# A layer with attention and a ternary feed-forward network on eight cores: where proj's weights lie, where plain weight quarters are copied, and the order of products at a layer's start

### Which function is being tuned?

```python
xn = layernorm(x)                                  # x: 16 x 2048 x 1024
qkv = xn @ Wqkv.T + bqkv                           # 16 heads of 64, attention over the 16 rows of a column
attn = softmax(mask + scale * q @ k.T) @ v
a = attn @ Wproj.T + bproj                         # "proj"
h = silu((xn @ w1.T) * w1s) * ((xn @ w2.T) * w2s)  # 1024 -> 4096
h = gelu((h @ h1.T) * h1s)                         # 4096 -> 4096, layer 0 of the kernel
h = gelu((h @ h2.T) * h2s)                         # 4096 -> 4096, layer 1
out = x + a + (h @ w3.T) * w3s                     # 4096 -> 1024, layer 2
```

### What was edited?

Two of the three parts concern DMA, the third the order of work.

- proj is done in pairs 8 and 9 of layer 0 instead of 8 to 11. Only its first weight unit passes through `raw`; the other three are loaded into the tile zK, which held the values v, once the last value product is done. The sixteen proj products stand between, before and behind the products of the two pairs, and VectorE's and SyncE's parts of proj follow them.
- In tile 0, `store_blocks` stores only the four sums of a gate unit. The three plain quarters are copied from DRAM to DRAM by `quarters`, on GpSimd's queue, three after each pair of layers 0 and 1 of tile 0. The slot of a gate unit is free when its sums and products are done. VectorE makes the sums one unit earlier.
- At the start of each layer M7 stands between M1 and M2, and the sums that it needs (S3, T3) are made earlier, and no longer wait for the "21" outputs; the scores stand third in the pair, with the value products right behind them; one copy of the next tile's layer norm moves ahead of a copy on ScalarE.

```diff
@@ -36,7 +36,7 @@
-PROJ_AT = (8, 9, 10, 11)
+PROJ_AT = (8, 9)
...
     for g in range(PAIRS[L]):
         out += [("L", L, g, a) for a in QUARTER]
-        if L == 0 and g in PROJ_AT:
-            out.append(("pj", PROJ_AT.index(g)))
+        if L == 0 and g == PROJ_AT[0]:
+            out.append(("pj", 0))
...
-        return [(0, "M1"), (0, "M2"), (0, "M6"), (0, "M7"), (0, "M5"), (1, "M1"), (0, "M3"), (0, "M4")]
+        return [(0, "M1"), (0, "M7"), (0, "M2"), (0, "M6"), (0, "M5"), (1, "M1"), (0, "M3"), (0, "M4")]
...
-WS_AT = {"S1": 1, "S3": 2, "S2": 3, "S4": 4}
-WS_SLOT = {"S1": 3, "S2": 2, "S3": 0, "S4": 1}
+WS_AT = {"S3": 1, "S1": 2, "S2": 3, "S4": 4}
+WS_SLOT = {"S1": 3, "S2": 0, "S3": 2, "S4": 1}
...
+    wpj = zt[K_][:, 0:6144].rearrange("p (u c) -> p u c", c=2048)
...
                 elif kind == "b":
                     j, two = divmod(i, 2)
                     g.wait_ge(p_u2 if two else p_u1, 4 * (j + 1))
-                    g.wait_ge(sw[i % 4], 112 * (i // 4 + 1))
+                    g.wait_ge(d_wc, 4 * (i + 1))
                 elif kind == "c":
                     s, w, m = BLOCKS[4 * i + 3]
                     g.wait_ge(p_s, s_at(t, s, w, m))
                 elif kind == "pj":
-                    g.wait_ge(p_pj, 16 * t + 4 * (i + 1))
+                    g.wait_ge(p_pj, 16 * t + 4)
...
+            def quarters(i):
+
+                j, w = divmod(i, 2)
+                for m, q in (("M1", 0), ("M2", 1), ("M4", 3)):
+                    n = BLOCK_AT[4 + j, w, m]
+                    g.dma_start(out=wc_d[n // 4, :, 512 * (n % 4):512 * (n % 4 + 1)],
+                                in_=wts[U_B + i, :, 512 * q:512 * (q + 1)]).then_inc(wq, 16)
...
-                        g.wait_ge(sw[i], 112 * 8)
+                        g.wait_ge(sw[i], 64 * 8)
+                    g.wait_ge(wq, 16 * 96)
                 g.dma_start(out=raw[:, n % NRAW, :], in_=source(u)).then_inc(wl[n % NRAW], 16)
+                if t == 0 and u[0] == "L" and u[1] < 2 and u[3] == "A22":
+                    quarters(16 * u[1] + u[2])
+                if u[0] == "pj":
+                    g.wait_ge(p_av, GBASE[t] + ngr(t))
+                    for i in range(3):
+                        g.dma_start(out=wpj[:, i, :], in_=wts[U_PJ + 1 + i, :, :]).then_inc(kl[i], 16)
...
             def store_blocks(u):
                 j, w = divmod(u, 2)
                 s.wait_ge(d_wc, 4 * (u + 1))
-                sl = slot_of(0, ("b", u))
-                for m, src in (("M1", raw[:, sl, 0:512]), ("M2", raw[:, sl, 512:1024]),
-                               ("M4", raw[:, sl, 1536:2048]), ("M5", wsum[:, u % 4, 0:512]),
-                               ("M6", wsum[:, u % 4, 512:1024]), ("M7", wsum[:, u % 4, 1024:1536]),
-                               ("M3", wsum[:, u % 4, 1536:2048])):
+                for i, m in enumerate(("M5", "M6", "M7", "M3")):
                     n = BLOCK_AT[4 + j, w, m]
-                    s.dma_start(out=wc_d[n // 4, :, 512 * (n % 4):512 * (n % 4 + 1)], in_=src).then_inc(sw[u % 4], 16)
+                    s.dma_start(out=wc_d[n // 4, :, 512 * (n % 4):512 * (n % 4 + 1)],
+                                in_=wsum[:, u % 4, 512 * i:512 * (i + 1)]).then_inc(sw[u % 4], 16)
...
-            def first_two(t, L):
+            def first_three(t, L):
 
                 w1 = weights(t, L, 0, "M1")
                 bank_free(t, L, 0, "M1")
@@ -647,19 +659,23 @@
                     pe.wait_ge(d_h0, 64 * t + 60)
                 else:
                     pe.wait_ge(a_g, g_at(t, L - 1, 14, "21"))
-                most = 15
-                chain(t, L, 0, "M1", w1, 0, most)
+                chain(t, L, 0, "M1", w1, 0, 15)
                 w2 = weights(t, L, 0, "M2")
                 bank_free(t, L, 0, "M2")
-                chain(t, L, 0, "M2", w2, 0, most)
-                if L == 0:
-                    pe.wait_ge(d_h0, 64 * t + 64)
-                else:
+                chain(t, L, 0, "M2", w2, 0, 15)
+                if L:
                     pe.wait_ge(a_g, g_at(t, L - 1, 15, "11"))
-                chain(t, L, 0, "M1", w1, most, 16).then_inc(p_m, 1)
+                elif t:
+                    pe.wait_ge(d_h0, h_at(t, 15, "11"))
+                else:
+                    pe.wait_ge(d_h0, 61)
+                chain(t, L, 0, "M1", w1, 15, 16).then_inc(p_m, 1)
+                product(t, L, 0, "M7")
                 if L:
                     pe.wait_ge(a_g, g_at(t, L - 1, 15, "21"))
-                chain(t, L, 0, "M2", w2, most, 16).then_inc(p_m, 1)
+                else:
+                    pe.wait_ge(d_h0, 64 * t + 64)
+                chain(t, L, 0, "M2", w2, 15, 16).then_inc(p_m, 1)
...
             def proj(t, n):
                 oc, h = divmod(n, 2)
                 Th = TOKS[t] // 2
-                u = ("pj", oc // 2)
-                if n % 4 == 0:
-                    pe.wait_ge(*loaded(t, u))
+                w = raw[:, slot_of(t, ("pj", 0)), :] if n < 4 else wpj[:, n // 4 - 1, :]
+                if n == 0:
+                    pe.wait_ge(*loaded(t, ("pj", 0)))
+                elif n % 4 == 0:
+                    pe.wait_ge(kl[n // 4 - 1], 16 * (t + 1))
                 if n == 0:
                     pe.wait_ge(d_ao, 2 * (GBASE[t] + ngr(t)))
                 if n >= 4:
                     pe.wait_ge(d_pj, 16 * t + n - 3)
                 for k in range(CH):
                     mm = pe.matmul(out=PS[:, 4 + n % 4, 0:Th],
-                                   lhsT=raw[:, slot_of(t, u), k * 256 + (oc % 2) * P:k * 256 + (oc % 2 + 1) * P],
+                                   lhsT=w[:, k * 256 + (oc % 2) * P:k * 256 + (oc % 2 + 1) * P],
                                    rhs=zw[H_][:, k, h * Th:(h + 1) * Th],
                                    start=(k == 0), stop=(k == CH - 1))
                 mm.then_inc(p_pj, 1)
...
                             if L == 0:
-                                if i == (2 if g == 0 else 0) and g < ng:
+                                if i == (3 if g == 0 else 2) and g < ng:
                                     scores(t, g)
-                                if i == 3 and 1 <= g <= ng:
+                                if i == 2 and 1 <= g <= ng:
                                     attend(t, g - 1)
-                                if g in PROJ_AT and i in (1, 2, 4, 5):
-                                    proj(t, 4 * PROJ_AT.index(g) + (1, 2, 4, 5).index(i))
+                                if g in PROJ_AT and i:
+                                    proj(t, 8 * PROJ_AT.index(g) + i - 1)
+                                if g in PROJ_AT and i == 6:
+                                    proj(t, 8 * PROJ_AT.index(g) + 6)
                             product(t, L, p, m)
+                            if L == 0 and g in PROJ_AT and i == 6:
+                                proj(t, 8 * PROJ_AT.index(g) + 7)
...
+                    if t == 0:
+                        v.wait_ge(sw[WS_SLOT[name]], 64 * 8)
+                    elif name == "S3":
+                        v.wait_ge(d_h0, h_at(t, 15, "22"))
+                    elif name == "S2":
+                        v.wait_ge(d_h0, h_at(t, 15, "21"))
...
+                    v.wait_ge(d_h0, h_at(t, hi - 1, "12") if t and name != "T4" else 64 * t + 4 * hi)
...
-                    v.wait_ge(a_g, g_at(t, L - 1, hi - 1, "21"))
+                    v.wait_ge(a_g, g_at(t, L - 1, hi - 1, "21" if name == "T4" else "12"))
...
                         input_sum(t, 0, ("T1", "T2", "T3")[j - 11], 1)
                     elif j == 14:
                         input_sum(t, 0, "T1", 2)
-                    elif j == 15:
                         input_sum(t, 0, "T2", 2)
                         input_sum(t, 0, "T3", 2)
+                    elif j == 15:
+                        weight_sum(t, 0, 0, "S3")
                         weight_sum(t, 0, 0, "S1")
                     gate(t, j, "12")
+                input_sum(t, 0, "T1", 3)
+                input_sum(t, 0, "T3", 3)
                 step_21(t, 19, 0)
                 step_21(t, 19, 1)
                 gate(t, 15, "21")
-                input_sum(t, 0, "T1", 3)
                 input_sum(t, 0, "T2", 3)
-                weight_sum(t, 0, 0, "S3")
                 weight_sum(t, 0, 0, "S2")
-                input_sum(t, 0, "T3", 3)
                 weight_sum(t, 0, 0, "S4")
...
                 for i in range(32):
-                    block_sums(i)
+                    for u in ((0, 1) if i == 0 else (29, 30) if i == 28 else (i + 2,) if i == 29 else (i + 1,)):
+                        if u < 32 and i < 30:
+                            block_sums(u)
+                    if i == 31:
+                        weight_sum(t, 0, 0, "S3")
                     direct_gate(t, i, 0)
                     direct_gate(t, i, 1)
                     if i in (12, 14, 16):
@@ -1150,11 +1175,10 @@
                     elif i in (28, 29, 30):
                         input_sum(t, 0, ("T1", "T2", "T3")[i - 28], 2)
```

(96 more changed lines are left out.)

### Where does the old version spend its time?

One profiled execution on the slowest core, in us unless ns is written; L12 is line 12 of the kernel. 1 busy time (PEld: TensorE's weight loads), 2 busy tenths in 40 slices (PEclk: granted clock), 3 DMA queues, 4 the chain that ended last, 5 costly groups with the idle time before them and its releaser, 6 DMA issues.

```text
span 5009.6 us, 83281 instructions; the slowest of 8 cores (4990.1 to 5009.6 us)
## 1 busy us (share of the span) xinstructions
PE 4826.8 (96%) x29392; PEld 2692.5 (54%) x29392; DVE 2431.8 (49%) x3285; ACT 1414.1 (28%) x2451; POOL 565.4 (11%) x1074
## 2 busy tenths in 40 slices
PE   8889999999999999999999999999999999989999
PEld 4445556555545555555555555555555555545555
DVE  5455343556734335567343355673433556734334
ACT  4122122155311221553112215531121254311121
POOL 1011011111000111111011111110011111101110
PEclk9999999999999999999999999999999999999999
DMA  8987666766565557665665575656655755555556
GB/s 167 207 152 127 128 110 118 155 158 185 103 127 116 109 108 154 156 182 98 131 120 108 102 163 153 179 102 130 119 102 113 166 152 173 102 135 106 112 107 135
DMA packets 212801, 672.41 MB, mean 134 GB/s; under 512 B 23856, under 2 KB 52656, under 8 KB 212400
## 3 DMA queue, kind: packets, MB, share of 16 engines
q0 software_dynamic: 152320, 553.72, 54.5%
q1 hardware_dynamic: 59936, 113.27, 8.4%
q10 hardware_dynamic: 144, 0.09, 0.0%
HBM read 1040.27 MB, written 62.91 MB: 220 GB/s over the span
## 4 chain that ended last, share of the span: by engine, by line
PE 87%; DMA 5%; SPq 3%; issue 2%; DVE 2%; ACT 0%; DVEq 0%; POOL 0%; POOLq 0%; ACTq 0%
PE PS L637 64%; PE PS L555 16%; DMA raw<-wts 5%; SPq L403 3%; PE PS L726 3%; PE PS L484 2%; DVE wsum L926 1%; PE PS L582 1%; DMA wc<-wsum 0%; PE PS L466 0%; PE PS L708 0%; DVE zD L946 0%; PE PS L688 0%; DVE zA L946 0%; POOL raw L351 0%
## 5 line engine op out<-in xcount | busy, mean ns | idle before, releaser
L351 POOL DMA_DIRECT2D raw<-wts x832 | 441.8, 534 | 3847.1 <-PE PS L637 3183.3
L961 DVE TENSOR_TENSOR Vb<-PS,Vb 128x416 f32<-128x416 f32 (+1 forms) x180 | 105.3, 585 | 1236.0 <-ACT Vb L1403 1210.4
L926 DVE TENSOR_TENSOR wsum<-raw 128x2048 bf16<-128x2048 bf16 x360 | 424.1, 1219 | 84.0 <-DMA raw<-wts 65.3
L555 PE MATMUL PS<-zG,raw 128*128 128x416 bf16 (+1 forms) x2208 | 421.7, 339 | 0.0
L555 PE MATMUL PS<-zJ,raw 128*128 128x416 bf16 (+1 forms) x1856 | 365.6, 339 | 0.3 <-ACT zK L1288 0.2
L1403 ACT ACTIVATE Vb<-PS 128x416 f32<-128x416 f32 (+1 forms) x180 | 92.2, 512 | 893.5 <-PE PS L637 887.4
L555 PEld LDWEIGHTS PS<-zG,raw 128*128 128x128 bf16 x2208 | 216.1, 98 | 171.8
L637 PE MATMUL PS<-zA,wsum 128*128 128x416 bf16 (+1 forms) x1600 | 293.3, 336 | 6.8 <-DVE wsum L926 3.5
L637 PE MATMUL PS<-zD,wsum 128*128 128x416 bf16 (+1 forms) x1600 | 295.0, 338 | 3.1 <-DVE zH L946 3.0
L637 PE MATMUL PS<-zC,wsum 128*128 128x416 bf16 (+1 forms) x1600 | 293.4, 336 | 1.8 <-DVE Ub L968 1.4
L637 PE MATMUL PS<-zG,raw 128*128 128x416 bf16 (+1 forms) x1600 | 294.2, 336 | 0.0
(11 more groups left out here) (189 smaller groups left out, 7037.3 us busy)
## 6 DMA issues: line engine op xcount, KB each, us to landing
raw<-wts POOLq DMA_DIRECT2D x832, 512.0 KB, 8.9
raw<-wc POOLq DMA_DIRECT2D x224, 512.0 KB, 4.5
wc<-wsum SPq DMA_DIRECT2D x128, 128.0 KB, 9.2
wc<-raw SPq DMA_DIRECT2D x96, 128.0 KB, 8.0
zK<-x SPq DMA_DIRECT2D x24, 512.0 KB, 8.7
smb<-xf SPq DMA_DIRECT2D x16, 416.0 KB, 5.6
t<-xf SPq DMA_DIRECT2D x16, 416.0 KB, 5.3
part<-smb SPq DMA_DIRECT2D x16, 416.0 KB, 3.0
```

Source lines behind the costliest of these rows:

```text
L351: g.dma_start(out=raw[:, n % NRAW, :], in_=source(u)).then_inc(wl[n % NRAW], 16)
L555: mm = pe.matmul(out=PS[:, bank, 0:Th], lhsT=wt[:, k * P:(k + 1) * P], rhs=rhs, start=(m in OPENS and k == 0), stop=(k == 3), skip_group_c ...
L926: v.tensor_tensor(out=wsum[:, WS_SLOT[name], :], in0=a, in1=b, op=op).then_inc(d_ws, 1)
L961: v.tensor_tensor(out=Vb[:, 0:Th], in0=PS[:, 3, 0:Th], in1=Vb[:, 0:Th], op=ALU.add).then_inc(d_22, 1)
```

### How long did it take before?

| what | value |
|---|---|
| time, median of 3 runs | 5366.0 us (5023.66 to 5789.48) |
| profiled execution, its own time | 5011.1 us |
| its span, slowest core (2) | 5009.6 us; the cores 4990.1 to 5009.6 us |
| TensorE (PE) busy | 4826.8 us, 96% of the span |
| VectorE (DVE), ScalarE (ACT), GpSimd (POOL) busy | 2431.8, 1414.1 and 565.4 us |
| granted TensorE clock, mean of the eight cores | 0.986 to 0.988 |
| DMA | 672.41 MB, mean 134 GB/s |

### Did it help?

The edit saved 3.0% of the run time.

| | before | after |
|---|---|---|
| all timed runs, median | 5194.83 us (5018.46 to 5789.48, 4 runs) | 5254.05 us (4868.84 to 5754.19, 4 runs) |
| ratio, after to before | | 0.970, 95% interval 0.9658 to 0.9742 |
| profiled execution, its own time | 5011.1 us | 4872.1 us |
| its span, slowest core | 5009.6 us | 4870.5 us |

A forecast was written before the change was run, and what follows sets the result against it. TensorE, busy 96% of the span, was taken as the bound, so gains come from its idle time and lower clock: 92 + 34 + 12 + 10 = 148 us off 5011 gives 4863 us, 4832 to 4930 in 8 of 10 cases.

The forecast's parts named there:

- waits for a slot that comes free only when the pair before has ended: Layer 0, proj pairs: TensorE waits fifteen times, three a tile, for a proj unit's slot; together 75.8 us.
- Proj, 92 us: Proj pairs of layer 0: 92 of 97 us of waits and slower products behind them go.
- The slower products behind each stop: Proj pairs: products behind each wait run slower, about 1.4 us each time, or 21 us.
- The 5 us that the prediction kept for a late residual or load: Proj pairs: 5 of the 97 us stay, for a residual or a load that comes late.
- Tile 0's gate products, 34 us: Gate products of tile 0: 34 us gained of 40 us lost to idle time and lower clock.
- That a slot no longer waits for stores to land: Gate products of tile 0: three of seven stores leave, and a slot no longer waits for stores; within 34 us.
- the DMA engines then keep up: Gate products of tile 0: the DMA engines, full at share 1.04, should keep up with fewer stores.
- The copies move to layers with a DMA share near 0.7, which have room: Layers that take the copies: DMA share near 0.7 leaves room; no cost was counted.
- Tile 0's start of layer 0, 12 us: Layer 0's start in tile 0: 15.8 us of 41 idle, 9.5 one wait for a load; 12 us gained.
- The other starts, 10 us: Starts of layers: M7 hides part of the other waits for weight sums; 10 us with the clock behind them.
- The rival of the prediction: Every tile: late units, crowding copies and a late VectorE bring 15 us waits; near 4935 us, within 2%, chance 0.11.

### Why the prediction missed the measured median, and which of its terms held

**The main cause.** The kernel is 3.0% faster (0.970, 0.9658 to 0.9742) because TensorE no longer stops fifteen times for a proj weight unit: those waits were 75.8 us, with 30 us of slower products behind them, and 6.5 us are left, in one wait. With the proj part alone on the kernel before the profiled execution took 4910.3 us, 100.8 less than 5011.1; with the proj part alone taken out of the changed kernel it took 4960.0, 87.9 more than 4872.1. Of the 139.0 us between 5011.1 and 4872.1 that is 63 to 73%. Both are differences of single executions.

**Why the stops were there.** The prediction took them for waits for a slot that comes free only when the pair before has ended. That is shown: with the same four units in the same slots, and only the four proj products of each pair moved from behind its first product to behind its third, the waits fell from 75.8 to 7.2 us and the kernel took 4915.9 us (ratio 0.9804, 0.9784 to 0.9823). It needed neither the room in zK nor fewer bytes: a unit lands 6 to 10 us after the pair before has ended, and it was due 2.6 to 2.8 us after it, then 7.6 to 8.4. The move to zK gains 5.6 us over that in one pair of profiled executions, which is not told apart from nothing.

**The step that failed: from the profile to the forecast time.** The prediction added up 148 us, took them from the profiled execution's 5011 and gave 4863 us, 4832 to 4930. The profiled execution of the change took 4872.1 us, 9 off. But the median of all timed runs is 5254.05 us (4868.84 to 5754.19), far outside the range. The runs of the kernel before had lain between 5023.66 and 5789.48 us with a median of 5366.0, so the profiled execution was below all of them; the range was worked out from durations in that one trace and left out a spread (766 us) that is five times the gain. What the sum forecasts is the difference between two profiled executions, and that was measured at 139.0 us. A median of a few runs of a kernel whose runs lie that far apart can't be forecast from it, and the range should have had room for the spread that was known.

**Term by term.**
- Proj, 92 us: 100.8 when done alone, 87.9 when taken out last. By the medians of the cores the stretch from the first proj product to layer 1 gives 93.1 us in the change, 83.0 in tiles 1 to 4 and 10.1 in tile 0; with proj alone tile 0 gives 19.6. The slower products behind each stop were counted at 1.4 us, read from one stop, and that was too low: over the fifteen stops of that core they cost 1.3 to 2.9 us each, 30.2 in all, so the stops cost 106 us, not 97. In tile 1, for one, eight products take 2.93 us and not 1.57, and the sixteen behind them 4.29 and not 2.98:

```profile
1455.61 2.93 PE L726 MATMUL PS<-zH,raw 128*128 128x416 bf16 x8 [5.01 <-DMA raw<-wts]
1458.34 4.29 PE L637 MATMUL PS<-zF,wsum 128*128 128x416 bf16 x16
```

- The 5 us that the prediction kept for a late residual or load were too few: in tile 0 there are three such stops, of 6.5, 4.0 and 7.1 us on the slowest core, in tiles 1 to 4 none. With the proj part alone two were left there, of 2.7 and 8.3 us.
- Tile 0's gate products, 34 us: 32.0 by the medians of the cores (205.8 to 173.8), 28.6 between the slowest ones. That a slot no longer waits for stores to land holds for `raw` alone, and that the DMA engines then keep up was not so: their share is 1.01 after, as it was 1.04, and the four sums still have to land before VectorE may write their slots of `wsum` again. It waits 23.4 us for that in this stage, which TensorE sees as 9.4 us for gate outputs.
- "The copies move to layers with a DMA share near 0.7, which have room": this was the wrong step inside the sum. With the plain quarters stored out of `raw` again in the changed kernel, layers 0 to 2 of tile 0 got 23.2 us shorter (725.2 to 702.0, medians of the cores), while the gate products got 39.5 longer. So more than half of what the copies free they take back later, and the net is 16 us (17.7 by the kernel's time); it was counted as 34. The share in layer 0 rose from 0.68 to 0.93 and in layer 1 from 0.61 to 0.90; with six copies a pair in layer 1 it was 1.00, and layers 1 and 2 took 413.2 us, not 379.2. The prediction put no price on a copy.
- Tile 0's start of layer 0, 12 us: between the slowest cores nothing was gained. 9.50 us of waiting for a load and 5.81 for a sum became one wait of 12.22 for the gate outputs. VectorE came late to them because the weight sum that was moved ahead of them waited 16.30 us for stores of sums to land. By the medians the way from there to proj is 1.8 us shorter, and with the old order of work put back in the changed kernel tile 0 as a whole is 6.5 us shorter, so in tile 0 the new order gained nothing and seems to cost time.
- The other starts, 10 us: with the old order of work put back the kernel took 16.5 us more (4888.6). Tiles 1 to 4 give 4 to 8 us each on the slowest core, and 16 us together by the medians of before and after; there the wait of 2.99 us for the sum of M6's weights has become one of 0.92 for `Ub`, and the gate products take 1.9 us longer for the sums that were moved into them.
- The rival of the prediction (new waits of 15 us in every tile, 4935 us) came true in tile 0 alone, by the two causes it named: the copies, and VectorE, which waits in order for a residual of proj.

By the medians the sum is 93 us for proj, 16 for the other starts and 29 for the rest of tile 0 (205.8 + 174.2 + 374.0 less 173.8 + 172.4 + 379.2), 138 us, where the prediction had 92, 10 and 46, 148 us. That the total came so near is in part luck: the starts gave 6 more than their term, tile 0 gave 17 less, and in proj's own term slower products that were counted too low stand against new stops in tile 0.

**The clock.** Of 139.1 us 48.6 are TensorE's own busy time, and nearly all of them lie where stops went: 27.7 between the first proj product and layer 1 in tiles 1 to 4, 11.0 between layer 0's start and proj there, 8.4 in tile 0's gate products. Behind a stop of 7.49 us the granted clock is 0.50 in the microsecond in which the stop ends, the lower of its two levels (1.2 of 2.4 GHz); behind the 6.48 us stop eight products take 2.72 us, not 1.46. The Trainium skill, page "TensorE: Matmul & The Clock Gate", section "What's actually happening", calls the lower clock the default and says that "activity releases the throttle"; the trace agrees, with 0.50 behind a stop and 1.00 in the stretch from 300 to 436 us, of whose 136 us TensorE is busy 131.8.

### What carries over to other kernels?

When an engine waits for a load into a slot of a ring, read two times ahead of anything else: when the slot is given free, and how long after that the load lands. If the first use can be put behind work that is ready, that distance is bought with one line, and without a byte of memory: here it gave 95 of the 101 us that the whole proj part gave. Look also for what the other engines do in order: a sum that is made early can be a loss, if it waits for a store and stands ahead of an output that is wanted. Traffic that is moved out of a full stage is not free where it lands: price it by the DMA share it adds there, and spread it: against the kernel that stored the quarters, three copies a pair over two layers made tile 0's layers 23 us longer, and six a pair in one layer 33 us.

### What did the runs show of the hardware?

**A copy in DRAM costs more than its bytes.** In 280 us of layer 1 the copies (three a pair) raise the DMA share from 0.61 to 0.90, and what is moved only from 114 to 136 GB/s. A pair of tile 0 takes 18.2 us, so a copy that writes 128 KB adds about 0.29 x 18.2 / 3 = 1.8 us of all sixteen engines, while a weight unit of 512 KB takes at most 0.61 x 18.2 / 4 = 2.8 us: a quarter of the bytes for nearly two thirds of the time. The packets in the same 280 us split it. Those of the copies (1 KB) take 163 ns each and 0.21 of the engines' time, those of the weight loads (4 KB) take 390 ns each, and 348 without the copies. So a copy itself costs 1.3 us, nearly half of a weight unit's 2.8, and the rest is that it slows the loads beside it. SyncE's loads get longer too. Issues and their median time to landing, in the 140 us around tile 0's proj products: first the kernel after (from 380 us), then the changed kernel with the stores put back, so without copies (from 407 us):

```profile
raw<-wts POOLq DMA_DIRECT2D x21, 512.0 KB, 15.7
wc<-wts POOLq DMA_DIRECT2D x15, 128.0 KB, 17.9
smb<-xf SPq DMA_DIRECT2D x4, 384.0 KB, 8.5
t<-xf SPq DMA_DIRECT2D x4, 384.0 KB, 10.4
```

```profile
raw<-wts POOLq DMA_DIRECT2D x25, 512.0 KB, 12.9
smb<-xf SPq DMA_DIRECT2D x4, 384.0 KB, 5.3
t<-xf SPq DMA_DIRECT2D x4, 384.0 KB, 8.0
```

The Trainium skill, page "DMA: Bandwidth & Descriptors", section "Rules for kernel authors", says that queues of different engines all run on the same sixteen DMA engines and interleave. The trace agrees: the copies stand in GpSimd's queue, and SyncE's loads of residuals take 8.5 and 10.4 us with them and 5.3 and 8.0 without.

**A late load holds up more than its reader.** VectorE takes its instructions in order, as the 16.30 us ahead of two gate outputs showed. In its timeline of the kernel after two residuals are late as well:

```profile
493.54 1.14 DVE L1071 SCALAR_TENSOR_TENSOR t<-PS,vecs_sb,t 128x384 f32<-128x384 f32 x2 [10.47 <-DMA t<-xf]
...
513.38 1.14 DVE L1071 SCALAR_TENSOR_TENSOR t<-PS,vecs_sb,t 128x384 f32<-128x384 f32 x2 [11.05 <-DMA t<-xf]
```

Behind the first TensorE waited 3.98 us for a bank of proj. Behind the second VectorE's addition to `Xb` (`pair_11`) came at 514.4, so ScalarE's gelu and its copy to `Ub` came after that, and TensorE waited 7.13 us at 516.3 for `Ub`, with which proj has nothing to do. This second stop is there without the copies too (7.7 us on the slowest core, and on three of the eight cores), so the copies are not needed for it; that it comes of four residuals a pair is argued and was not tested.

**Where the DMA engines are full, a wait for stores reaches TensorE.** In the gate products and at layer 0's start VectorE waits for the stores of sums that free `wsum` (total us, times, longest):

```profile
DVE wsum L914 <- DMA wc<-wsum: 23.4, 7, 12.2
...
DVE wsum L947 <- DMA wc<-wsum: 16.3, 1, 16.3
```

One of the seven was 12.2 us, and behind it TensorE stood for 7.49. Why this one took so long is not shown; on the seven other cores TensorE's longest wait in the gate products was 6.8 us at most, and on two of them 1.3 us or less. The 16.3 us are those of the weight sum that was moved ahead; the kernel before waited there too, 12.8 to 21.4 us on its eight cores, but behind the last gate outputs.
